# One attention and feed-forward kernel: score banks lent to the up projection, and weighted values taken two cycles at a time

**Profiler page.** The page is one execution under the profiler, slowest core; times in us unless marked ns, Lnnn a source line. Parts: engine busy times, 40 slices in busy tenths (PEclk is TensorE's granted clock), DMA queues, the critical chain, the costliest instruction groups (busy, mean ns, idle before and its releaser), DMA issues.

```text
span 1708.8 us, 43529 instructions; the slowest of 8 cores (1690.7 to 1708.8 us)
## 1 busy us (share of the span) xinstructions
PE 1538.2 (90%) x16388; PEld 686.7 (40%) x16428; DVE 908.1 (53%) x1139; ACT 1369.4 (80%) x1560; POOL 264.8 (15%) x392
## 2 busy tenths in 40 slices
PE   4786999996996799698998999999999899899997
PEld 2343554442432344234434534533543443453343
DVE  4547998835887687624433522622633442445333
ACT  3456867746998889699999999999999999999700
POOL 1111111120111112211211021022112102101201
PEclk9898999998999899899999999999999999999999
DMA  9998675497788645613613433342542442335156
GB/s 205 232 193 251 221 234 183 136 287 219 224 282 298 205 156 162 199 57 131 173 60 108 138 99 104 133 108 63 166 122 69 155 133 68 112 102 155 41 199 218
DMA packets 79587, 273.45 MB, mean 160 GB/s; under 512 B 10644, under 2 KB 18836, under 8 KB 77592
## 3 DMA queue, kind: packets, MB, share of 16 engines
q1 hardware_dynamic: 42680, 163.15, 31.0%
q0 software_dynamic: 36704, 107.51, 22.1%
HBM read 217.66 MB, written 53.49 MB: 159 GB/s over the span
## 4 chain that ended last, share of the span: by engine, by line
PE 34%; ACT 32%; issue 11%; DMA 10%; DVE 9%; ACTq 1%; POOL 0%; DVEq 0%; SPq 0%; POOLq 0%
ACT PTW L965 29%; PE pw L1522 8%; PE pw L1452 5%; PE pw L1473 5%; PE pw L1401 4%; DMA xbuf<-x_rot 3%; PE pw L1577 3%; PE pw L1540 3%; PE pw L1389 2%; PE pw L1482 2%; DMA bcf<-r_sc 2%; DMA twb<-wdnT 1%; DMA q_sc<-kst 1%; DVE cacc L1101 1%; DVE stat L1059 1%
## 5 line engine op out<-in xcount | busy, mean ns | idle before, releaser
L965 ACT ACTIVATE PTW<-pw 128x1024 bf16<-128x1024 f32 x1024 | 1012.2, 1028 | 93.6 <-PE pw L1454 67.5
L1452 PE MATMUL pw<-qT,ktg 64*128 64x512 bf16 x1024 | 392.3, 384 | 34.1 <-ACT PTW L965 30.2
L1454 PE MATMUL pw<-qT,ktg 64*128 64x512 bf16 x1024 | 394.0, 385 | 0.0
L1473 PE MATMUL pw<-PTW,vg 128*32 128x512 bf16 x4096 | 318.9, 388 | 5.4 <-DVE rd L1219 5.4
L1522 PE MATMUL pw<-xf,ring 64*128 64x256 bf16 x4096 | 273.2, 274 | 46.3 <-DVE pre L1253 26.9
L1522 PEld LDWEIGHTS pw<-xf,ring 64*128 64x128 bf16 x4096 | 206.2, 95 | 102.6 <-issue 68.2
L1452 PEld LDWEIGHTS pw<-qT,ktg 64*128 64x128 bf16 x1024 | 95.6, 93 | 301.8 <-issue 271.4
L1540 PE MATMUL pw<-wdn_b,hT 64*128 64x512 bf16 x1600 | 206.6, 377 | 10.9 <-DVE twb L1298 10.2
L1482 PE MATMUL pw<-PTW,ones_bf 128*32 128x512 bf16 x2048 | 201.1, 383 | 0.0
L793 POOL DMA_DIRECT2D recs<-rd x128 | 64.6, 511 | 484.8 <-DVE rd L1221 484.6
L1298 DVE SCALAR_TENSOR_TENSOR twb<-pw,r2t,twb 128x512 f32<-128x512 f32 x32 | 24.0, 751 | 215.2 <-PE pw L1540 207.0
(11 more groups left out here) (136 smaller groups left out, 1747.4 us busy)
## 6 DMA issues: line engine op xcount, KB each, us to landing
ring<-wup_sc SPq DMA_DIRECT2D x96, 512.0 KB, 4.0
xbuf<-x_rot SPq DMA_DIRECT2D x14, 2048.0 KB, 10.1
twb<-wdnT SPq DMA_DIRECT2D x28, 512.0 KB, 7.0
twb<-wupP SPq DMA_DIRECT2D x27, 512.0 KB, 6.9
st_a<-wdnT SPq DMA_DIRECT2D x18, 512.0 KB, 9.1
kt_sc<-kst POOLq DMA_DIRECT2D x16, 512.0 KB, 7.8
vp_sc<-vst POOLq DMA_DIRECT2D x16, 512.0 KB, 7.3
hb<-wupP SPq DMA_DIRECT2D x16, 512.0 KB, 12.1
```

What stands on the lines that cost most here:

```text
L965: s.activation(PTW[n % NPT][:, :], pW[n % 2][:, :], AF.Exp, bias=0.0, scale=SCALE).then_inc(a_e, 1)
L1452: t.matmul(pW[n % 2][:, 0:QTS], ktg[0:64, kc * 128:(kc + 1) * 128], qT[g % 2][0:64, col:col + QTS], start=True, stop=True)
L1454: t.matmul(pW[n % 2][:, 512:512 + QTS], ktg[64:128, kc * 128:(kc + 1) * 128], qT[g % 2][64:128, col:col + QTS], start=True, stop=True).the ...
L1473: ins = t.matmul(pNum[quad * 32:quad * 32 + 32, 0:QTS], vg[:, kc * 128 + quad * 32:kc * 128 + quad * 32 + 32], PTW[n % NPT][:, hd * 512:hd ...
```

**Timings so far.**

| what | before |
|---|---|
| measured time, three runs | 1714.13 us (1711.0 to 1715.72) |
| the profiled execution's own time | 1710.38 us |
| its span on the slowest core | 1708.8 us (other cores from 1690.7) |
| TensorE busy in the span | 1538.2 us, 90% |
| ScalarE busy | 1369.4 us, 80% |
| VectorE busy | 908.1 us, 53% |
| mean granted clock of TensorE | 0.975 |
| chain that ended last, by engine | TensorE 34%, ScalarE 32%, issue 11%, DMA 10%, VectorE 9% |
| one load of a ScalarE function table | 1.28 us, two around each GELU |

**Task.**

```
xn  = layernorm(x)                                   # x: (2, 8192, 1024)
q   = xn @ q_w.T + q_b
xd  = depthwise_conv(xn, width 3, stride 2) + conv_b # 4096 rows for keys and values
k, v = xd @ k_w.T + k_b, xd @ v_w.T + v_b
att = softmax(q k^T / 8) @ v                         # 16 heads of 64
h   = gelu(rmsnorm(xn) @ ternary(w_up).T)            # w_up: 4096 x 1024
f   = rmsnorm(h) @ ternary(w_down).T                 # w_down: 1024 x 4096
y   = x + att @ out_w.T + out_b + f
```

**Modification.**

- Values and sums of exps of two cycles run one after the other at the start of each even cycle, in place of one cycle's in each cycle.
- A GELU falls on an odd cycle. Its burst has six U pairs, written to `pw3`, `pW[0]`, `pW[1]`, `pw3`, `pW[0]`, `pw3`, and the next two score tiles come after the burst; before, the first came ahead of it.
- The ring of up weights has four tiles instead of three.
- The factors of the rows (`bcf`) have two buffers and are loaded ahead; the rows of tile 1 are loaded ahead of its ring tiles.
- The first x tile goes to a tile of its own (`tbx`) and is added by GpSimd afterwards; the second threshold no longer holds its place in the stream of U pairs; VectorE's first ternary visit of a cycle comes ahead of the block's copies.

```diff
-THR0, XF0 = 9, 12
+THR0, XF0 = 9, 15
+BURST_BANK = (3, 0, 1, 3, 0, 3)
@@ plan
-            elif kind == "T":
-                break
             else:
+                if c % 2 == 0:
+                    break
...
-                for n in range(4 if seq[k][0] == "U" else 1):
+                for n in range(len(BURST_BANK) if seq[k][0] == "U" else 1):
...
+        if off == 0 and 1 in due and c >= due[1]:
+            burst.setdefault(c, []).append(("T", 1, 0, 1))
+            due.pop(1)
@@ gpsimd
+            if n == 1:
+                e.wait_ge(d_r1, 16)
+                load_scale(0)
+                load_scale(1)
...
                     if p[1] == NPR - 1:
-                        for q in range(3):
+                        load_rows(1)
+                        for q in range(NRING):
                             load_ring(e, NPR + q)
-                        load_rows(1)
...
+            for u in range(1, NFU - 1):
+                if c == GELU_AT[u - 1] + 12:
+                    load_scale(u + 1)
@@ down_out on VectorE
-            v.wait_ge(g_xo, t + 1)
+            if t == 0:
+                v.wait_ge(v_tern, NTERN)
+            else:
+                v.wait_ge(g_xo, t + 1)
...
+            if t == 0:
+                v.tensor_scalar(rows, pF[0][:, 0:512], r2, None, ALU.mult).then_inc(v_dn, 1)
+            else:
+                v.scalar_tensor_tensor(rows, pF[0][:, 0:512], r2, rows, ALU.mult, ALU.add).then_inc(v_dn, 1)
@@ VectorE's cycle
             for i in dn_groups(c - 1):
                 down_out(i)
+            todo = list(VISITS.get(c, ()))
+            for vis in todo[:1]:
+                visit(vis)
             if c % CPB == 0 and CPB * NBLK >= c > 0:
                 block_sums(c // CPB - 1)
@@ TensorE, up
+                if UP_BANK[q] < 3:
+                    t.wait_ge(a_e, 2 * GELU_AT[u - 1] + UP_BANK[q] + 1)
+                take_banks(UP_BANK[q])
@@ TensorE's cycle
         for c in range(NPAIR + 1):
+            if c % 2 == 0 and c >= 2:
+                values(c - 2)
+                values(c - 1)
+                sums_of_exps(c - 2)
+                sums_of_exps(c - 1)
+            if GELU_C.get(c, NFU - 1) < NFU - 1:
+                for p in pieces(c):
+                    feed_forward(p)
+                scores(2 * c + 2)
+                scores(2 * c + 3)
+                continue
             scores(2 * c + 2)
             for p in GAP.get(c, ()):
                 feed_forward(p)
             scores(2 * c + 3)
             if c == THR_PE[0]:
                 threshold(0)
-            if c >= 1:
-                values(c - 1)
             for p in BURST.get(c, ()):
                 feed_forward(p)
```

More of the change, by code:

```diff
@@ L45 @@
 NYT = 8
+NRING = 4
 OUT_BANK = (0, 1, 2, 3, 6, 7, 4, 5)
@@ L153 @@
 VISITS, VISIT_AT, THR_PE = pace()
-UP_AT = [max([XF0 + 1] + [VISIT_AT[v] + 2 for v in TERN_NO if VL[v][1] == 0 and VL[v][2] // 2 == p]) for p in PORD]
+UP_AT = [max([XF0 + 2] + [VISIT_AT[v] + 2 for v in TERN_NO if VL[v][1] == 0 and VL[v][2] // 2 == p]) for p in PORD]
 DN_AT = [max(VISIT_AT[v] for v in TERN_NO if VL[v][1] == 1 and VL[v][2] == fc) + 2 for fc in DORD]
@@ L162, in stream @@
     for s in range(NPR):
-        if s == 14:
-            yield "T", 1
         yield "U", s
@@ L191, in plan @@
     k = off = 0
+    due = {1: THR_PE[1]}
     for c in itertools.count(2):
@@ L233, in plan @@
                 sums_at[x], k = c, k + 1
-            elif kind == "T" and c >= THR_PE[x]:
-                burst.setdefault(c, []).append((kind, x, 0, 1))
-                k += 1
     return gap, burst, gelu_at, sums_at
@@ L258 @@
 BY_DVE = [any(p[0] == "U" and p[1] == q for c in BURST for p in BURST[c]) for q in range(NPR * NFU)]
+UP_BANK = [3] * (NPR * NFU)
+for _u in range(NFU - 1):
+    UP_BANK[NPR * (_u + 1):NPR * (_u + 1) + len(BURST_BANK)] = BURST_BANK
+    assert [p[1] - NPR * (_u + 1) for p in BURST[GELU_AT[_u]] if p[0] == "U"] == list(range(len(BURST_BANK)))
 UP_NOS = [1 + sum(BY_DVE[n] == BY_DVE[q] for n in range(q)) for q in range(NPR * NFU)]
@@ L364, in build_nc @@
     halo_t = sb("halo_t", [128, G * NOWN], BF16)
-    bcf = sb("bcf", [128, TS], BF16)
+    bcf = [sb(f"bcf{i}", [128, TS], BF16) for i in range(2)]
     scope_f = ExitStack()
@@ L403, in build_nc @@
     scope_r = ExitStack()
-    ring = [sb(f"ring{i}", [128, 2 * D], BF16, scope_r) for i in range(3)]
+    ring = [sb(f"ring{i}", [128, 2 * D], BF16, scope_r) for i in range(NRING)]
     scope_r.close()
@@ L471, in build_nc @@
     v_xf, d_xf, d_r1, d_bcf = sem("v_xf"), sem("d_xf"), sem("d_r1"), sem("d_bcf")
-    d_wst, d_ring1, d_ring, v_up = sems("d_wst", 3), sems("d_ring1_", 3), sems("d_ring", 3), sem("v_up")
+    d_wst, d_ring1, d_ring, v_up = sems("d_wst", NRING), sems("d_ring1_", NRING), sems("d_ring", NRING), sem("v_up")
     d_ob, d_ow, d_xo2, d_yp = sem("d_ob"), sem("d_ow"), sems("d_xo2", 2), sems("d_yp", 2)
@@ L479, in build_nc @@
         sem(n) for n in ("p_up", "a_g", "v_acc", "p_ss", "v_ss", "a_l2", "a_e2", "v_rms", "v_r2"))
+    g_x0 = sem("g_x0")
     g_xo, p_dn, v_y, p_out, v_out = (sem(n) for n in ("g_xo", "p_dn", "v_y", "p_out", "v_out"))
-    d_yt, d_y = sems("d_yt", NYT), sems("d_y", NYT)
+    d_y = sems("d_y", NYT)
+    d_yt = d_xa[0] + d_xa[1]
     SMALL = 6 * 16
@@ L515, in ring_landed @@
         s, q0 = (d_ring1, NPR) if q < 2 * NPR else (d_ring, 2 * NPR)
-        return s[q % 3], 16 * sum(n % 3 == q % 3 for n in range(q0, q + 1))
+        return s[q % NRING], 16 * sum(n % NRING == q % NRING for n in range(q0, q + 1))
     def sub_rows(t, u, a):
@@ L525, in q_cols, with xo_of @@
                 qwT_in[:, lo:hi].rearrange("(g p) c -> p g c", p=128))
+    def xo_of(t):
+        return tbx if t == 0 else xo[t % 2]
     def sqb(u):
@@ L533, in load_ring @@
         p = PORD[q % NPR]
-        e.wait_ge(p_up, q - 2)
+        e.wait_ge(p_up, q - NRING + 1)
         if q < 2 * NPR:
[L536 to L539, removed]
+            e.wait_ge(d_wst[q % NPR % NRING], 16 * (q % NPR // NRING + 1))
+        if q < NPR + NRING:
+            e.wait_ge(d_wst[q % NRING], 16 * n_slot(NPR, q % NRING, NRING))
+        e.dma_start(out=ring[q % NRING][:, :], in_=wup_sc[p * 128:(p + 1) * 128, :]).then_inc(ring_landed(q)[0], 16)
     def sp_program(e):
@@ L602, in store_pair @@
             e.wait_ge(v_tern, UP_NO[s])
-            e.dma_start(out=wup_sc[p * 128:(p + 1) * 128, :], in_=ring[s % 3][:, :]).then_inc(d_wst[s % 3], 16)
+            e.dma_start(out=wup_sc[p * 128:(p + 1) * 128, :], in_=ring[s % NRING][:, :]).then_inc(d_wst[s % NRING], 16)
         ahead = {6: (0, 1, 2), 10: (3, 4), 12: (5, 6), 14: (7, 8)}
@@ L724, in pool_program, with load_scale @@
                     allow_slow_non_contiguous=True).then_inc(d_r1, 16)
+        def load_scale(u):
+            if u >= 2:
+                e.wait_ge(v_xf, u)
+            e.dma_start(out=bcf[u % 2][:, :], in_=bass.AP(r1_sc, u * TS, [[0, 128], [1, TS]])).then_inc(d_bcf, 16)
         for n in range(NGR):
+            if n == 1:
+                e.wait_ge(d_r1, 16)
+                load_scale(0)
+                load_scale(1)
             store_fm(("K", n), 0, kt_sc, n * CKV)
@@ L761, in load_rows @@
                 wait_all(e, xnT_free)
-                e.wait_ge(d_r1, 16)
             for h in range(2):
@@ L766, in load_rows @@
                             ).then_inc(d_xf, 16)
-            e.dma_start(out=bcf[:, :], in_=bass.AP(r1_sc, u * TS, [[0, 128], [1, TS]])).then_inc(d_bcf, 16)
         load_rows(0)
@@ L776, in xo_load @@
                 e.wait_ge(v_tern, NTERN)
-            e.dma_start(out=xo[t % 2][:, :], in_=sub_rows(x_rot, u, SUB[j])).then_inc(d_xo2[t % 2], 16)
+            e.dma_start(out=xo_of(t)[:, :], in_=sub_rows(x_rot, u, SUB[j])).then_inc(d_xo2[t % 2], 16)
         def xo_add(t):
             e.wait_ge(d_xo2[t % 2], 16 * (t // 2 + 1))
-            e.tensor_tensor(xo[t % 2][:, :], xo[t % 2][:, :], obc[:, :], ALU.add).then_inc(g_xo, 1)
+            e.tensor_tensor(xo_of(t)[:, :], xo_of(t)[:, :], obc[:, :], ALU.add).then_inc(g_xo, 1)
         def part_store(t):
             e.wait_ge(v_y, 2 * t + 2)
+            if t == 0:
+                e.wait_ge(g_xo, 1)
+                e.tensor_tensor(xo[0][:, :], xo[0][:, :], tbx[:, :], ALU.add).then_inc(g_x0, 1)
+                e.wait_ge(g_x0, 1)
             e.dma_start(out=y_sc[t * 128:(t + 1) * 128, :], in_=xo[t % 2][:, :]).then_inc(d_yp[t % 2], 16)
@@ L818, in pool_program @@
                     if p[1] == NPR - 1:
-                        for q in range(3):
+                        load_rows(1)
+                        for q in range(NRING):
                             load_ring(e, NPR + q)
-                        load_rows(1)
-                    elif p[1] + 3 < 2 * NPR:
-                        load_ring(e, p[1] + 3)
+                    elif p[1] + NRING < 2 * NPR:
+                        load_ring(e, p[1] + NRING)
```

(48 more changed lines are left out.)

**Effect.** Change in run time: +1.0%.

The changed kernel is slower: 1729.95 and 1731.41 us against 1712.86 us for the median of before, a ratio of 1.0104 with a 95% interval of 1.0083 to 1.0125; one more execution, which is not in the ratio, took 1731.54 us. (In two further executions one half of the cores ran at a lower clock, with 1761.93 and 1767.22 us; comparisons leave such executions out.) I had forecast 1676 us and a range of 1652 to 1702.

The account below looks back on a forecast made before the run. TensorE and ScalarE were taken as both nearly full. Gains of 20, 8, 7 and 10 us, less 7 us for the two-cycle run, summed to 38 us faster: likeliest 1676 us, range 1652 to 1702.

Parts of the forecast that it names:

- values of two cycles in one run put the next score tile close behind ScalarE's need; I charge 7 us: In the attention cycles, running two cycles' values together brings the next score tile close to ScalarE's need; 7 us lost.
- the strongest way to the other side: Even cycles: score tile waits behind two cycles' values and sums; 0.25 us in 240 cycles, 60 us lost, about 1736 us.
- TensorE and ScalarE are both nearly full: In a stretch of down projections, TensorE is busy for all of 10 us and ScalarE for 9.59.
- Fewer down projections behind the last exp, 20 us: Two more pairs in seven bursts take some 28 us from the cycles; down projections move up, gaining 20 us at the end.
- Fewer copies by ScalarE, 8 us: In the attention cycles, ScalarE loses 14 copies of 0.59 us, a gain of 8 us.
- shorter waits after the GELUs, 7 us: ScalarE's waits for score matmuls after GELUs, 15.2 us in the attention's second part, shrink by say 7 us.
- Six pairs just fit: In a GELU's burst, six pairs at 2.04 us take 12.2 us, just fitting in 12.3; scores come about on time.
- Rotating PSUM tiles free TensorE from VectorE's copies: In the bursts, TensorE stands 23.0 us behind VectorE's copies out of one PSUM tile; with rotating tiles six pairs fit.
- Early loads, 10 us: First GELU no longer ends with a late factor load, first down projection no longer waits for its x tile: 10 us.

**Why the prediction was wrong.**

I forecast 1676 us for the whole change, and it measured 1730 us, 1% slower than before. The main cause is the run of values and sums of exps of two cycles ahead of the even cycle's score tile. With that order alone put back to one cycle in each cycle, and all else of the change kept, the kernel took 1672 us, 2.2% faster than before; put alone into the kernel before, it raised the time from about 1708 to 1779 us (one execution, and a profiled core of another with a span of 1775.2 us).

- **The step that failed: "values of two cycles in one run put the next score tile close behind ScalarE's need; I charge 7 us".** The time between the first and the last exp fell by 62.7 us when the order alone was put back. The mechanism was named, also as the strongest way to the other side (0.25 us in 240 cycles, 60 us), but it got a tenth of its size in the sum and 0.08 as a chance. The timeline of the kernel before could have shown it. An exp takes 1.03 us, only two score tiles exist, and a tile can't be begun until the exp that last read it is done. TensorE started its score matmuls 1.08 or 1.09 us apart, with other work between them. The run took 1.41 us (24 matmuls), which with the 0.32 us from the start of the score matmul ahead makes 1.73 us between two score matmuls. The late tile's exp started another 0.54 us after its score matmul, 2.27 us in all, while ScalarE had work for only 1.68 us of them; so it stood 0.59 or 0.60 us every second cycle. What that costs depends on where it falls. Between down projections, where TensorE has no gap before, part of the wait comes back, since the other score tiles then stand ready: two cycles take 4.52 us against 4.34. Where TensorE runs no piece of a projection, nothing comes back: 4.37 us against 3.7. Counted over the starts of the exps, putting the order back saved 22.2 us in the first 142 cycles (342.3 against 320.1 us), 27.3 us in the 112 later pairs of cycles that carry down projections alone, and the rest of the 62.7, some 13 us, in the other pairs.
- **The run bought nearly nothing.** Two cycles' values and sums in one run took 1.41 us, and 2 x 0.76 us in two. With only the sums of two cycles in one run, and the values in each cycle, the wait was 0.28 us, two cycles between down projections took 4.32 us, and the kernel took 1674 and 1690 us where the kernel before took 1718 to 1725.
- **"TensorE and ScalarE are both nearly full": right, but read too kindly.** Between projections it was TensorE that set the pace, busy for 10.00 of 10 us, and a gap in it is lost. After the change it had 9.51 of 10.
- **Fewer down projections behind the last exp, 20 us: right.** The time behind the last exp fell by 25.2 us, and with the order of values as before, bursts of six against bursts of four made it 24.5 us shorter.
- **Fewer copies by ScalarE, 8 us, and shorter waits after the GELUs, 7 us: wrong.** With the two-cycle run out of the way, bursts of six against bursts of four lengthened the time from the first to the last exp by 6.3 us (1220.0 against 1213.7), where I had counted 15 us less; with the 24.5 us behind the last exp, and by the measured times, about 15 us were left of 35. Taking copies from ScalarE gained nothing that the traces show: with bursts of four, two cycles that carry an up projection and its copy took 4.35 us, and two that carry down projections and no copy 4.33, so the copy did not set the pace. The seven pairs of cycles with a later GELU took 113.8 us in sum with six pairs and 102.9 with four. "Six pairs just fit" left out the ring: it holds four pairs, so the fifth and the sixth are loaded inside the burst. In the changed kernel the sixth pair of the second burst waited 2.40 us for its load and ran in 3.40 us instead of 1.92, and ScalarE stood 3.86 us behind that GELU where before it did two exps and then stood 1.04.

TensorE in that burst, and ScalarE's exp behind it:

```profile
775.19 5.42 PE L1565 MATMUL pw<-xf,ring 64*128 64x256 bf16 x96
...
780.80 3.67 PE L1565 MATMUL pw<-xf,ring 64*128 64x256 bf16 x64 [0.19 <-DVE pre L1280]
...
786.87 3.40 PE L1565 MATMUL pw<-xf,ring 64*128 64x256 bf16 x32 [2.40 <-DMA ring<-wup_sc]
...
790.64 4.98 ACT L992 ACTIVATE PTW<-pw 128x1024 bf16<-128x1024 f32 x5 [3.86 <-PE pw L1499]
```

- **Rotating PSUM tiles free TensorE from VectorE's copies: right.** From 780 to 1600 us that wait fell from 23.0 to 1.3 us. The Trainium skill (Perfetto Trace Analysis, "Matmuls") says that independent groups of matmuls should rotate through PSUM banks so that their copying out overlaps; the trace agrees with these 23.0 and 1.3 us.
- **Early loads, 10 us: right in kind, half in size.** The early loads alone (with the ring of four, the second threshold moved and the first visit put ahead) made the kernel 22 us faster. At the two places that I had counted ScalarE's idle time fell by 13.0 us, 10.0 at the first down projections and 3.0 behind the first GELU. I had missed ScalarE's 10.41 us of idle at 417 us, behind the scaling of the first tile's rows, of which 6.3 went. And the first GELU was not cured: with one-cycle runs and bursts of six ScalarE stood 13.15 us behind it, since TensorE now waited 5.10 us for the ring's load in that burst and then ran 64 matmuls in 5.63 us, where 3.67 us is their time at full clock.

The sum by the runs, with bursts and loads as I had them: loads 22, bursts 15, together 37 us faster. That this is near the 45 that I had for both is luck: the loads gave twice what I counted and the bursts less than half. Against it stands the run, some 60 us and not 7.

The Trainium skill (Perfetto Trace Analysis, "Optimization Strategy") says of a gap that repeats on the engine that should be saturated that it can mean too few buffers for the next tile. The repeated 0.60 us is of that kind here: two score tiles cover a distance of 1.08 us and not one of 1.73.

**What to carry to other kernels.**

Where an engine feeds another through two buffers, look at the longest distance between two feeds, not at the sum of the work: here a piece of 1.41 us between two score tiles cost some 60 us over 512 cycles, and the same work in pieces of 0.76 us left no wait. The loss is largest where the fed engine would otherwise run without a pause, since its idle time is then lost outright (4.37 us against 3.7 for two cycles, and 4.52 against 4.34 where the feeder was full). Joining two short pieces in one is worth only what it saves in itself (0.11 us here), and is paid for by the distance it makes. When a burst gets longer, count the buffers of every input that it eats as well as the ones that it fills: with a ring of four, the fifth or the sixth pair of a burst waited for its load.

**What the runs showed of the hardware that I had not expected.**

Short pauses of TensorE in a burst can cost more than their length, by the clock. In the changed kernel's first burst TensorE paused 2.93 us behind a copy and, one pair later, 2.59 us behind a load. The granted clock was 1.00 from 590 to 593 us and 0.50, which is 1.2 of 2.4 GHz, from 600 to 603; the 0.77 and 0.72 of the two stretches of 10 us around it are means over both levels.

```profile
599.68 6.55 PE L1565 MATMUL pw<-xf,ring 64*128 64x256 bf16 x64 [2.59 <-DMA ring<-wup_sc]
```

```profile
600.00:603.00 3.00, 3.00 (x32) 2.48 (x29) 0.00 (x0) 0.00 (x0) 0.00 (x0) 0.50 1.01 411
```

The 64 matmuls that take 3.67 us at full clock took 6.55. The Trainium skill (TensorE: Matmul & The Clock Gate, "HAM oscillation — how this bites in real kernels") describes waits for loads between short groups of matmuls that leave the next group at half rate; the trace agrees with the 6.55 against 3.67 us. It does not happen each time: the sixth pair of the second burst ran in 3.40 us behind a pause of 2.40 us, but with the order of values put back it ran in 1.92 us, at a clock of 1.00, behind a pause of 2.42 us. What decides between the two was not tested.
